# Experts' hidden tiles over four banks in a batched attention and expert kernel

### What does this kernel compute?

```python
h = tok_mixer(x)                                   # exp(k), exp(bias) sums, sigmoid(q), projection, layernorm
h = concatenate([h, take(W_E, x_txt) * sqrt(256)], axis=1)      # (8, 384, 256)
h = h + attn(layernorm(h))                         # 16 heads of 16, window of relative embeddings on keys and values
h = h + ffn(layernorm(h))

def ffn(x):
    weights = routing(x)                           # sigmoid zone, top-2 fallback, normalised
    gate = einsum('btd,edi->beti', x, Wg)          # 8 experts, 256 -> 256
    up = einsum('btd,edi->beti', x, Wu)
    e_out = einsum('beti,eid->betd', silu(gate) * up, Wd)
    return einsum('bte,betd->btd', weights, e_out)
```

### What does the change do?

- Hidden tiles 1, 3 and 5 of each batch put gate and up into banks 4 and 5 of PSUM, which the down tiles use later; the others stay in G and U. A tile waits for the tile before it in its own bank. The first down tile waits until hidden tile 5 is out of these banks.
- ScalarE writes silu into the hidden tile of the ring, and VectorE multiplies it in place by the up tile.
- The fillers between the two passes (hppp) are gone. One more down tile stands after the values' projection, one more in the first pass and one more in the transposes of the attention; a half tile stands in item 0 of the first pass and two whole tiles in items 22 and 23. In the second pass the down tiles of items 2 and 4 move to 1 and 3, and that of item 23 comes before the values.
- In the first round ScalarE makes the high parts of the experts' weights, after items 8, 11, 20 and 23 of the first pass; GpSimd makes only the low parts. Two memsets of GpSimd move ahead of the text row's scaling.

```diff
--- before.py
+++ after.py
@@ -88,16 +88,18 @@
 FILL_MIX = [("residual", ""), ("mix_in", ""), ("turn_x2", ""), ("mix_sums", ""), ("router", "h"),
             ("mix_out", ""), ("router_zone", "h"), ("mix_norm", "h"), ("router_rank", "hh"),
             ("norm_stats", "h"), ("norm_scale", ""), ("rank_sum", "hhh"), ("turn_norm", "h"), ("router_pick", ""),
-            ("project_qk", ""), ("project_rel", "h"), ("project_v", "hppphppp")]
-FILL_MAXIMA = "." + 6 * "g" + "ppp" + 14 * "g"
+            ("project_qk", ""), ("project_rel", "h"), ("project_v", "hppphpppp")]
+FILL_MAXIMA = 6 * "g" + "pppp" + 12 * "g" + "hh"
 WEIGHTS_MAXIMA, WEIGHTS_ATTEND = (10, 18), (2, 12)
+WEIGHTS_HIGH = (8, 11, 20, 23)
 VALUE_TILES = (2, 0, 1)
-FILL_NEGATE = "hppp"
-FILL_ATTEND = {2: "p", 4: "p", 6: "p", 11: "p", 17: "p", 23: "p"}
-FILL_OUT = [("turn_outputs", "hhh"), ("turn_attn", "hhhhhpp"), ("turn_weights", "ppp"), ("rel_values", "p")]
+FILL_NEGATE = ""
+FILL_ATTEND = {1: "p", 3: "p", 6: "p", 11: "p", 17: "p", 23: "p"}
+FILL_OUT = [("turn_outputs", "hhh"), ("turn_attn", "hhhhhppp"), ("turn_weights", "ppp"), ("rel_values", "p")]
 FILL_ROUTER = "hhh"
 FILL_REST = 9 * "h" + 5 * "ppphhhh" + "ppp" + "ppp" + "ppp"
 R_TILES = 6
+OTHER_BANKS = (1, 3, 5)
 R_DIST = 4
 ZONE_LO = float(np.float32(0.5 - np.log(4.0 / 3.0)))
 ZONE_HI = 0.5
@@ -181,7 +183,6 @@
         x2_hi = sb("x2_hi", [P, KT, T], F32R)
         x2_lo = sb("x2_lo", [P, KT, T], F32R)
         wgt = sb("wgt", [P, TT, NE])
-        silu = sb("silu", [P, T])
         hT = sb("hT", [P, 4, T])
         stat = sb("stat", [P, TT, 6])
         mv = sb("mv", [P, TT, 2])
@@ -363,13 +364,13 @@
                 name, t, half = halves.pop(0)
                 if half == 0:
                     flush()
+                assert t < R_TILES or seen["down"] >= 2 * ((t - R_TILES) // FT + 1)
                 held = 0
                 if name == "up" and half == 0 and state["spare"] and not state["in_attend"]:
                     held, state["spare"] = state["spare"], 0
                 steps.append((name, t, half, held))
                 if name == "up" and half:
                     seen["up"] += 1
-                    assert t < R_TILES or seen["down"] >= 2 * ((t - R_TILES) // FT + 1)
                     late.append(("hidden", t))
 
             def down_tile():
@@ -420,6 +421,8 @@
                 steps.append(("maxima", n))
                 if not ffn and n in WEIGHTS_MAXIMA:
                     steps.append(("more_weights", WEIGHTS_MAXIMA.index(n)))
+                if not ffn and n in WEIGHTS_HIGH:
+                    steps.append(("weights_high", WEIGHTS_HIGH.index(n)))
                 fill(FILL_MAXIMA[n])
                 if late:
                     flush()
@@ -442,13 +445,15 @@
 
 
                 if n == ITEMS - 1:
+                    fill(FILL_ATTEND.get(n, ""))
                     steps.append(("values", AH // GRP - 1, VALUE_TILES[0], dict(at_start)))
                 g, at = divmod(n - 7, 6)
                 if g >= 0 and at < TT:
                     steps.append(("values", g, VALUE_TILES[at], dict(at_start)))
                 if n >= 9 and (n - 9) % 6 == 0:
                     steps.append(("copy", (n - 9) // 6))
-                fill(FILL_ATTEND.get(n, ""))
+                if n < ITEMS - 1:
+                    fill(FILL_ATTEND.get(n, ""))
                 if not ffn and n in WEIGHTS_ATTEND:
                     steps.append(("more_weights", len(WEIGHTS_MAXIMA) + WEIGHTS_ATTEND.index(n)))
             if not ffn:
@@ -499,6 +504,17 @@
 
         def spread_band(c, heads):
             return band_h[c * BR:(c + 1) * BR, :, heads, c * BR:c * BR + WR]
+
+        def gate_bank(n):
+
+            return S[:, 4] if n in OTHER_BANKS else G
+
+        def up_bank(n):
+            return S[:, 5] if n in OTHER_BANKS else U
+
+        def before_in_bank(n):
+
+            return n - 1 if n <= max(OTHER_BANKS) + 1 else n
 
         def down_at(i, spare):
 
@@ -975,8 +991,10 @@
             def hidden_tile(f, n, half, dst, hi, lo, done, free):
                 e, m = n // FT, n % FT
 
-                if n and half == 0:
-                    pe.wait_ge(free.sem, free.at(f, n))
+                if before_in_bank(n) > 0 and half == 0:
+                    pe.wait_ge(free.sem, free.at(f, before_in_bank(n)))
+                elif n == OTHER_BANKS[0] and half == 0:
+                    pe.wait_ge(r_act.sem, r_act.at(f, 1))
                 terms = [(ws, xs, k) for ws, xs in ((hi, x2_hi), (hi, x2_lo), (lo, x2_hi)) for k in range(KT)]
                 for j in range(3 * half, 3 * half + 3):
                     ws, xs, k = terms[j]
@@ -986,17 +1004,17 @@
                     mm.then_inc(done.sem, 1)
 
             def gate(f, n, half, held):
-                hidden_tile(f, n, half, G, wg_hi, wg_lo, gate_pe, silu_done)
+                hidden_tile(f, n, half, gate_bank(n), wg_hi, wg_lo, gate_pe, silu_done)
 
             def up(f, n, half, held):
                 if held:
                     pe.wait_ge(acc_done.sem, acc_done.at(f, acc_of(held)))
-                hidden_tile(f, n, half, U, wu_hi, wu_lo, up_pe, h_done)
+                hidden_tile(f, n, half, up_bank(n), wu_hi, wu_lo, up_pe, h_done)
 
             def down(f, e, i, spare, ups):
                 part = i // 2
                 if i == 0 or spare:
-                    pe.wait_ge(h_done.sem, h_done.at(f, ups if spare else FT * (e + 1)))
+                    pe.wait_ge(h_done.sem, h_done.at(f, ups if spare else max(FT * (e + 1), max(OTHER_BANKS) + 1)))
                 if i == 0 and e == 0:
                     pe.wait_ge(r_act.sem, r_act.at(f, 1))
                 if e and i != 1:
@@ -1047,6 +1065,11 @@
                 nc.scalar.activation(eq, S[:, 2].rearrange("p (m t) -> p m t", m=KT), ACT.Exp,
                                      bias=neg_bq[:], scale=-1.0).then_inc(mix_act.sem, 1)
 
+            def weights_high(b, n):
+                act.wait_ge(gu_loaded[n], 16)
+                nc.scalar.activation((wg_hi, wu_hi)[n // 2][:, expert_half(n)], w_d[:, expert_half(n)], ACT.Copy
+                                     ).then_inc(gu_high, 1)
+
             def prepare(b):
                 act.wait_ge(loaded[2], 16 * N_LOADS[2])
                 nc.scalar.activation(bq4[:], bq4[:], ACT.Copy, scale=AD ** -0.5).then_inc(consts, 1)
@@ -1157,11 +1180,12 @@
                 if half == 0:
                     return
                 act.wait_ge(gate_pe.sem, gate_pe.at(f, n + 1))
-                if n:
-                    act.wait_ge(h_done.sem, h_done.at(f, n))
-                nc.scalar.activation(silu[:], G[:, 0:T], ACT.Silu).then_inc(silu_done.sem, 1)
-
-            rounds(act, {"mix_in": mix_in, "prepare": prepare, "turn_norm": turn_norm,
+                if n >= R_TILES:
+                    act.wait_ge(down_pe.sem, down_pe.at(f, 2 * ((n - R_TILES) // FT + 1)))
+                nc.scalar.activation(hidden_tiles[n % R_TILES], gate_bank(n)[:, 0:T], ACT.Silu
+                                     ).then_inc(silu_done.sem, 1)
+
+            rounds(act, {"mix_in": mix_in, "weights_high": weights_high, "prepare": prepare, "turn_norm": turn_norm,
                          "project_qk": project_qk, "project_rel": project_rel, "maxima": maxima,
                          "negate": negate, "attend": attend, "copy": copy, "turn_weights": turn_weights,
                          "turn_attn": turn_attn, "turn_x2": turn_x2, "router": router, "gate": gate})
@@ -1466,9 +1490,8 @@
             def hidden(f, n):
                 dve.wait_ge(silu_done.sem, silu_done.at(f, n + 1))
                 dve.wait_ge(up_pe.sem, up_pe.at(f, n + 1))
-                if n >= R_TILES:
-                    dve.wait_ge(down_pe.sem, down_pe.at(f, 2 * ((n - R_TILES) // FT + 1)))
-                dve.tensor_tensor(hidden_tiles[n % R_TILES], silu[:], U[:, 0:T], ALU.mult).then_inc(h_done.sem, 1)
+                tile = hidden_tiles[n % R_TILES]
+                dve.tensor_tensor(tile, tile, up_bank(n)[:, 0:T], ALU.mult).then_inc(h_done.sem, 1)
 
             def accumulate(f, e, part, spare):
                 dve.wait_ge(down_pe.sem, down_pe.at(f, 2 * e + part + 1))
@@ -1527,18 +1550,19 @@
 
             def mix_sums(b):
 
+                if not later(b):
+
+                    ones = float(np.frombuffer(np.uint32(0x3F803F80).tobytes(), np.float32)[0])
+                    for st, value in ((k_st, ones), (q_st, 0.0)):
+                        nc.gpsimd.memset(st[:].rearrange("p h t -> p (h t)").bitcast(F32), value
+                                         ).then_inc(pool_consts, 1)
+                    pool.wait_ge(pool_consts, 7 + len(NEVER_WRITTEN))
+
                 pool.wait_ge(txt_loaded.sem, txt_loaded.at(b, 1))
                 if later(b):
                     pool.wait_ge(res_ready.sem, res_ready.at(b - 1, TT))
                 nc.gpsimd.tensor_tensor(hid[:, IT], txt_row[:], root_e[:].broadcast_to([P, E]), ALU.mult
```

(15 more changed lines are left out.)

### What did one profiled run look like?

One profiled execution on the slowest core, in us unless ns is written; L12 is line 12 of the kernel. 1 busy time (PEld: TensorE's weight loads), 2 busy tenths in 40 slices (PEclk: granted clock), 3 DMA queues, 4 the chain that ended last, 5 costly groups with the idle time before them and its releaser, 6 DMA issues. The chain is left out here.

```text
span 1179.7 us, 16827 instructions
## 1 busy us (share of the span) xinstructions
PE 1001.1 (85%) x5532; PEld 722.5 (61%) x5532; DVE 745.0 (63%) x1632; ACT 516.6 (44%) x836; POOL 262.4 (22%) x293
## 2 busy tenths in 40 slices
PE   4456689989898898989898898988889898988798
PEld 3221377637775577637776387746777377754687
DVE  5465366865578565883668655884658746785443
ACT  1264325662266523772256523664146622565210
POOL 1368131050211322040310402122210502113000
PEclk9778799999999999999999999999999999999799
DMA  7384205211070204202061101602042020702000
GB/s 149 96 208 143 43 5 131 58 32 29 7 161 19 41 20 108 61 19 56 5 156 31 38 23 38 131 19 41 19 109 61 21 53 5 169 2 43 14 1 14
DMA packets 100540, 70.16 MB, mean 59 GB/s; under 512 B 67659, under 2 KB 91723, under 8 KB 100331
## 3 DMA queue, kind: packets, MB, share of 16 engines
q1 hardware_dynamic: 99461, 68.43, 25.3%
q0 software_dynamic: 384, 1.05, 0.3%
q10 hardware_dynamic: 640, 0.10, 0.1%
HBM read 34.37 MB, written 16.31 MB: 43 GB/s over the span
## 5 line engine op out<-in xcount | busy, mean ns | idle before, releaser
L1609 POOL TENSOR_TENSOR bands<-scratch,one 64x432 f32<-64x432 f32 x128 | 119.2, 932 | 361.2 <-ACT scratch L1123 355.6
L1123 ACT ACTIVATE scratch<-S 128x768 f32<-128x768 f32 x192 | 154.8, 812 | 69.7 <-DVE S L1348 57.3
L1162 ACT ACTIVATE silu<-S 128x384 f32<-128x384 f32 x128 | 62.8, 491 | 278.9 <-PE S L983 185.7
L1327 DVE TENSOR_REDUCE maxima<-S 128x2 f32<-128x768 f32 x192 | 176.1, 951 | 10.1 <-PE S L858 7.9
L1348 DVE TENSOR_TENSOR S<-S,bands 64x144 f32<-64x144 f32 x384 | 154.7, 403 | 35.6 <-PE S L897 24.9
L1101 ACT ACTIVATE scratch<-scratch 32x240 bf16<-32x240 bf16 x224 | 145.2, 648 | 3.3
L1005 PE MATMUL S<-w_d,hT 128*128 128x256 f32 x576 | 136.4, 381 | 9.6 <-DVE res L1483 9.6
L853 PE MATMUL S<-k_st,q_st 128*128 128x384 bf16 x384 | 107.7, 336 | 29.2 <-ACT scratch L1095 11.5
L1005 PEld LDWEIGHTS S<-w_d,hT 128*128 128x128 f32 x576 | 107.2, 190 | 27.1 <-DVE res L1483 10.2
L897 PE MATMUL S<-q_st,k_st 128*128 128x384 bf16 x384 | 92.2, 335 | 21.8 <-ACT scratch L1123 20.5
L983 PE MATMUL S<-x_hi,wu_hi 128*128 128x384 f32 x256 | 77.5, 384 | 38.1 <-DVE hT L1471 33.8
(11 more groups left out here) (185 smaller groups left out, 1659.3 us busy)
## 6 DMA issues: line engine op xcount, KB each, us to landing
bands<-d_band_s SPq DMA_DIRECT2D x16, 864.0 KB, 8.7
q_st<-scratch SPq DMA_DIRECT2D x48, 192.0 KB
k_st<-scratch SPq DMA_DIRECT2D x48, 192.0 KB, 3.1
d_band_w<-bands SPq DMA_DIRECT2D x32, 240.0 KB, 3.8
scratch<-d_band_t SPq DMA_DIRECT2D x32, 120.0 KB, 3.2
out<-scratch SPq DMA_DIRECT2D x8, 384.0 KB, 2.6
x_in<-in_x SPq DMA_DIRECT2D x8, 256.0 KB, 3.6
w_d<-in_L_ffn_Wg SPq DMA_DIRECT2D x2, 1024.0 KB, 8.9
```

Source lines behind the costliest of these rows:

```text
L1123: nc.scalar.activation(dst, S[:, c0:c0 + 2, PAD:PAD + T], ACT.Exp).then_inc(exp_done.sem, 1)
L1327: dve.tensor_reduce(dst, S[:, c0:c0 + 2, PAD:PAD + T], AX, ALU.max).then_inc(max_done.sem, 1)
L1609: nc.gpsimd.tensor_tensor(bands[rows, :, :, 2 * pair:2 * pair + 2].rearrange("p i w h -> p h i w"), win, one[rows].unsqueeze(2).unsqueeze( ...
```

### How fast was the old version?

| | |
|---|---|
| time, median of 3 (lowest to highest) | 1181.3 us (1176.19 to 1184.11) |
| the profiled execution: its time, its span | 1182.4 us, 1179.7 us |
| TensorE matmul busy | 1001.1 us (85%) |
| TensorE weight load busy (overlaps the matmuls) | 722.5 us (61%) |
| VectorE busy | 745.0 us (63%) |
| ScalarE busy | 516.6 us (44%) |
| GpSimd busy | 262.4 us (22%) |
| mean granted TensorE clock | 0.952 of full speed |

### What happened to the run time?

New time over old: 0.957, so faster.

| | before | after |
|---|---|---|
| time, median (lowest to highest) | 1178.74 us (1173.80 to 1184.11, 4 runs) | 1127.82 us (1125.33 to 1130.41, 4 runs) |
| ratio after / before, 95% interval | | 0.957 (0.951 to 0.962) |
| span of the profiled execution | 1179.7 us | 1123.2 us |
| mean granted TensorE clock | 0.952 | 0.971 |

A forecast was written before the change was run, and what follows sets the result against it. TensorE's order of work was taken to set the pace. Per batch 5 (banks) - 1 (behind projections) + 1.5 (second pass) = 5.5 us, seven times, 38 us off: 1144 us, range 1124 to 1166 us.

The forecast's parts named there:

- The premise: Steady loop: TensorE's order of work sets the pace, so only time in which it waits can be won.
- The forecast's round of 135.5 us: Steady loop: a batch was taken to last about 135.5 us, with TensorE busy in 122 of them.
- The banks: Mixer stage: own banks for tiles 1, 3 and 5 let TensorE reach the norm's transposes 5 us earlier per batch.
- The cost behind the projections: First down tile waits for hidden tile 5, about 1 us idle; one more down tile before the first pass; 1 us back.
- The way to a slower kernel that the forecast named: Shortened stage only waits for band transfers, ScalarE's copies delay first batch over 10 us; near 1195 us; slower 0.04.
- The second pass and the gap before it: Second pass: moved down tiles fill waits for exponential (1.7 us) and accumulator (1.3 us), about 1.5 us; gap given no value.
- Counting nothing for the first round: First batch: without high copies GpSimd is done sooner, against a 6.27 us exponential wait, but ScalarE copies mid-band; counted as nothing.

### Why was the prediction right, and which terms it had wrong?

The kernel went from 1178.7 to 1127.8 us, where 1144 us was forecast, within 1124 to 1166 us: 51 us less, where the forecast's sum was 38 us, so the time lies near the lower end of the range. **The main cause is that TensorE, which sets the pace of the steady rounds, no longer stands in front of occupied banks and in the second pass, and that its clock no longer falls in these stages.** Put back alone, the single gate and up banks cost 26.2 us (1154.06 us), and the old order of the filling matmuls costs 23.6 us (1151.38 us). The first round as before costs about 7 us (1134.51 us, one run). The three add up to 56.5 us, and the separate silu buffer, put back alone, costs another 17.0 us, against 50.9 us for the change as a whole by the medians: the parts overlap, or the rounds with a lower clock differ, and the runs don't separate the two.

**The premise missed a part.** The forecast held that only time in which TensorE waits can be won. But the same 5532 matmuls were busy for 979.7 instead of 1001.1 us, 21.4 of the 56.5 us by which the two profiled spans differ, and the granted clock rose from 0.952 to 0.971 on average. The forecast's round of 135.5 us fits the two rounds with the second pass at full clock (135.3 and 135.4 us); the mean of the six steady rounds is 136.7 us before and 129.8 us after.

**The banks, forecast 5 us per round, measured 4.4 in the stage.** The forecast: tiles 1, 3 and 5 in banks of their own let TensorE reach the transposes of the norm as soon as their input is written, 5 us earlier. That reason held. Up tiles waited 4.6 us for the hidden product (silu times up tile), which stood in VectorE's queue behind the norm (until 583.55) and two steps of the router (L1444, L1445), here the last of the three:

```profile
583.47 0.35 DVE L1444 TENSOR_TENSOR scratch<-scratch 128x192 f32<-128x192 f32 x1
583.85 0.35 DVE L1445 TENSOR_REDUCE scratch<-scratch 128x24 f32<-128x192 f32 x1
584.40 0.56 DVE L1471 TENSOR_TENSOR hT<-silu,S 128x384 f32<-128x384 f32 x1 [0.19 <-DVE scratch L1445]
```

With more banks TensorE reaches the transposes when their input is ready. Those transposes started 30.6 us behind the mixer's first matmul before (588.60 - 558.02) and 25.6 us after (556.39 - 530.81), 5.0 us earlier. The norm then is the limit, as forecast, with a wait of 1.29 us. Behind the transposes 0.5 us is lost again, in a wait for the hidden product. The Trainium skill (Perfetto Trace Analysis, Optimizing Tensor Performance, Matmuls) says that independent groups of matmuls should rotate through different PSUM banks, so that the emptying of one overlaps with the next group. The trace agrees: with single banks alone put back, 4.5 us of waits per stage return.

**What the forecast did not see in that term is the clock.** The stage took 32.5 us at a granted clock of 0.95 before and 28.1 us at 1.00 after; its busy time fell from 27.7 to 26.1 us for the same matmuls. In the kernel before, the piece with the wait of 2.68 us and the 4 us behind it (bounds, length, then busy time and instructions of TensorE's matmuls, its weight loads, VectorE, ScalarE and GpSimd, then the granted clock, the DMA share and GB/s):

```profile
580.00:585.00 5.00, 2.33 (x12) 2.01 (x12) 3.43 (x13) 0.48 (x1) 2.43 (x3) 1.00 0.00 0
585.00:589.00 4.00, 3.99 (x15) 3.90 (x16) 1.76 (x10) 0.66 (x2) 0.49 (x1) 0.57 0.00 0
```

TensorE was busy 2.33 of 5 us, and after that the granted clock stood at 0.57 for 4 us, mostly the lower of its two levels (1.2 GHz, against 2.4 GHz). So about 1.6 of the 4.4 us are faster matmuls, and 2.7 us waits: with single banks put back the stage still took 30.9 us in the two steady rounds in which it ran at 1.00. The Trainium skill (TensorE: Matmul & The Clock Gate, A second HAM failure mode: psum-queue depth-cycling) describes a kernel whose TensorE idles briefly between groups of matmuls, so that the clock swings between its two levels. The trace agrees: 0.57 and 1.00 lie within one stage. That the waits bring the lower clock about is likely, but not shown: with single banks the same 4.5 us of waits stood in rounds at 1.00 too.

**The cost behind the projections, forecast 1 us, measured 1.3 us.** The first down tile waits 0.7 us for hidden tile 5, and one more down tile stands there; the wait for the band, 1.2 us before, is filled. Rounds at full clock price the two: the projections took 20.1 us after, 19.1 us with single banks and 19.6 us with the old order, so the wait for the tile costs 1.0 us and the down tile 0.5 us. The way to a slower kernel that the forecast named, a shortened stage that only waits for the band, did not come: the first matmul of the first pass has no wait ahead of it.

**The second pass and the gap before it are the mis-sized term: 1.5 us forecast, 3.9 us measured** for first pass, gap, second pass and what is behind it. The forecast put down tiles into two waits of the second pass, for the last exponential (1.7 us) and for the accumulator of the down tiles (1.3 us). They shrank to 0.7 and 0.9 us, and at full clock the pass went from 30.1 to 28.9 us, 1.1 us and not 1.5. Two things were left out. One is the clock: before, the pass took 31.7 us in four of the six steady rounds, at 0.95; after, it took 28.9 us in all of them, so its mean fell by 2.2 us. The other is the gap. The forecast gave no value to taking the filling work out of the gap between the passes, as if it cost as much elsewhere. The gap went from 3.97 to 0.32 us, and the first pass and the stage behind the second got only 0.7 and 1.3 us longer; with the 0.5 us of the down tile behind the projections that leaves 1.2 us. In the first pass TensorE had been idle: 26.3 of 27.9 us busy before, 28.0 of 28.7 after.

With only the down tiles of the second pass back at their old places the kernel took 1138.46 us, 10.6 us more, and the pass again 30.0 us and 31.5 us in turn. With the whole old order back the pass took 30.1 us in every round, at full clock, while projections stood at 0.94 to 0.96 in four of six rounds; and with single banks put back and the new places kept, three of seven second passes ran at 0.94. So the places are worth 1.1 us per round; by which of the three, the runs don't tell. Which stage has the lower clock changes from kernel to kernel, and why no steady round after has it stays open.

**Counting nothing for the first round was wrong: it gave 6.4 us** (133.45 to 127.08 us). The forecast weighed only the weights' copies, which went from GpSimd to ScalarE. The exponential's wait of 6.27 us for GpSimd did go, and the second pass of that round became 3.7 us shorter, but its first pass became 3.6 us longer. With the first round of before put back, the wait returned (6.98 us), and first pass, gap and second pass together took 61.4 us; they took 59.7 us before, and 56.7 to 60.5 us in the five traces with the copies on ScalarE, so no gain of the copies is shown. What the forecast passed over is the two memsets, which stood behind the text row's arrival and in front of the norm's root: 5.3 us of GpSimd's time that ran at a moment when all waited for it. The mixer stage of the first round went from 31.9 to 28.0 us; it is 28.0 to 28.6 us in all five traces with the early memsets, and 31.9 and 34.0 us in the two with the late ones.

**Silu in place was taken as a detail, and is a condition.** With the separate silu buffer alone put back the kernel took 1144.83 us, 17.0 us more. The gate tiles had their banks all the same, but ScalarE stood 4.56 us at a silu whose buffer VectorE had not read yet, and the copy that the query projection needs stood behind it; that costs 1.4 us per round in the mixer stage, 9.5 us in seven. The rest came in stages that at full clock are about as long as without the buffer, in the trace two projections and three second passes at a granted clock of 0.90 to 0.94, and the first round, which has no experts and was 2.6 us longer. The Trainium skill (PSUM — Partial Sum Buffer, Engine vs sequencer instructions) says that ScalarE's queue is strictly first in, first out. The trace agrees: the copy's input was done at 433.64 (432.76 + 0.88), but the copy started at 435.76, right behind the second silu, and the projection waited 1.20 us for it.

### What carries over to other kernels?

When one engine sets the pace, price a filler by where it stands: here 3.65 us of work taken out of the gap between two passes cost about 2.5 us in three other stages, in one of which TensorE had been idle for 1.6 us. More banks help only as far as the queues behind them are free as well: a single buffer between ScalarE and VectorE can hold up an unrelated copy. And look at every instruction that a change moves in the first round too; here two memsets moved ahead of a wait took 3.9 us out of one stage, while no gain is shown for the four copies that changed engines.

### What did the runs show of the hardware that was not expected?

After a short wait of TensorE the granted clock fell in one round and not in the next. In the kernel before, the same wait of 1.67 us for the last exponential stood in two successive rounds; in the first the stretch behind it ran at a granted clock of 0.70, in the next at 1.00 (columns as in the table of stretches above):

```profile
667.40:673.00 5.60, 4.90 (x28) 1.70 (x28) 0.00 (x0) 1.19 (x3) 1.84 (x2) 0.70 0.35 73
804.40:808.40 4.00, 3.31 (x28) 1.18 (x28) 0.00 (x0) 1.18 (x3) 1.86 (x2) 1.00 0.09 21
```

The same 28 matmuls took 4.90 and 3.31 us. With single banks the mixer stage, the same instructions with the same 4.5 us of waits, was seen at granted clocks of 1.00, 0.95 and 0.90, in 30.9, 32.4 and 33.7 us. With the old order of the fillers put back, the 5 us from the start of the projections (437 to 442 us) ran at 0.72, behind waits of 1.27 and 0.52 us; TensorE was busy in all of the 5 us. The same stage ran at 1.00 in two other rounds. What decides which round is hit, the runs don't show.
